# Routed experts run in blocks of their own tokens, from lists in DRAM, with the scan alone between the two FFNs

### What does this kernel compute?

```python
def ffn(flat):                       # 4096 tokens x 256
    probs = softmax(flat @ router_w + router_b)          # 8 experts
    topk_probs, topk_idx = top_k(probs, 2)
    weights = zeros_like(probs).at[arange(T)[:, None], topk_idx].add(topk_probs)
    shared_out = gelu(flat @ sw1 + sb1) @ sw2 + sb2      # hidden width 512
    h1 = gelu(einsum('td,edh->teh', flat, rw1) + rb1[None])
    expert_out = einsum('teh,ehd->ted', h1, rw2) + rb2[None]
    return shared_out + einsum('ted,te->td', expert_out, weights)

def step(carry, inp):                # 8 chunks, one after the other
    mem, surp = carry
    k_c, v_c, th_c, eta_c, beta_c = inp
    grads = grad(loss_fn)(mem)       # through mem_fwd: w0, silu, w1, rms norm
    total = sqrt(sum(sum(g * g) for g in grads))
    clip = minimum(1.0 / (total + 1e-06), 1.0)
    new_surp = eta_c * surp - grads * clip
    return (beta_c * mem + new_surp, new_surp)

x = x + 0.5 * ffn(layernorm(x))
h = layernorm(x)                     # k, v, q and the gates come from h
x = x + mem_fwd(scan(step, h), q(h)) # every token uses the last memory
x = x + 0.5 * ffn(layernorm(x))
```

### What does the change do?

The routed experts no longer run on every tile. In each FFN a first pass over the 8 tiles does the layer norm, the router and the shared expert. VectorE and a few matmuls with a triangle of ones give each token a place in the lists of its two experts, and GpSimd writes its normalised row (272 floats, with weights and token number) there by indirect DMA, 8 per tile. After the last tile, VectorE works out tables (32 steps) for 39 blocks of 256 slots each (4096 x 2 / 256 + 7). The list of an expert is filled up to whole blocks. A block is loaded from DRAM, transposed, put through the two layers of its expert (whose number is loaded into a register) and scaled, and two indirect DMAs of 128 rows add the result to the rows of the tokens in DRAM. Each block's additions wait for those of the block before it. The 8 steps of the scan come between the FFNs, with filler matmuls (`keep_warm`) in their gaps; the application of the memory is threaded with the shared expert only.

```diff
+                    row = eng.value_load(rowi[0:1, b:b + 1], min_val=0, max_val=E * LIST - BT)
+                    if b >= NXG:
+                        eng.wait_ge(bx_ps.sem, bx_ps.at(o - NXG))
+                        eng.wait_ge(bi.sem, bi.at(o - NXG))
+                    src = xg_rows[bass.ds(row, BT), :].rearrange("(s p) x -> p s x", s=SUB)
+                    eng.dma_start(xg[:, b % NXG, :, :], src).then_inc(xg_ld[b % NXG].sem, 16)
...
+            def scatter(ph, t):
+
+                pool.wait_ge(row_ok.sem, row_ok.at(ph * NM + t))
+                event = sc[t % 2]
+                for k in range(2):
+                    for j in range(NT):
+                        pool.indirect_dma_start(
+                            out=xg_rows[:, :],
+                            out_offset=bass.IndirectOffsetOnAxis(ap=sidx[:, t % 2, k, j:j + 1], axis=0),
+                            in_=xrow[:, t % 2, j, :], in_offset=None).then_inc(event.sem, 16)
+
+            def add_blocks(ph):
+
+                for h, s in ((ph, t) for t in range(NM)):
+                    event, value = stored(h, s)
+                    pool.wait_ge(event.sem, value)
+                for b in range(NB):
+                    o = ph * NB + b
+                    if o > 0:
+                        pool.wait_ge(y_add.sem, y_add.at(o - 1))
+                    for s in range(SUB):
+                        pool.wait_ge(by.sem, by.at(o, s + 1))
+                        pool.indirect_dma_start(
+                            out=targets[ph][:, :],
+                            out_offset=bass.IndirectOffsetOnAxis(ap=oidx[:, b, s:s + 1], axis=0),
+                            in_=yb[:, b % NYB, s, :], in_offset=None,
+                            compute_op=ALU.add).then_inc(y_add.sem, 16)
...
+            for t in range(NM):
+                if t + 1 < NM:
+                    ln_rstd(0, t + 1)
+                scatter(0, t)
+            add_blocks(0)
+            for a in range(NM):
+                scan(a)
+            ln_rstd(1, NM)
+            k_rms(NM)
+            for t in range(NM):
+                if t + 1 < NM:
+                    ln_rstd(1, NM + t + 1)
+                if t > 0:
...
+            def blocks(ph):
+                def turn(b):
+                    o = ph * NB + b
+                    pe.wait_ge(xg_ld[b % NXG].sem, xg_ld[b % NXG].at(ph * ((NB - 1 - b % NXG) // NXG + 1) + b // NXG))
+                    if b >= 2:
+                        pe.wait_ge(bx_lo.sem, bx_lo.at(o - 2))
+                    for c in range(DC):
+                        for s in range(SUB):
+                            last = pe.transpose(ps_s[b % 2][:, c * BT + s * 128:c * BT + (s + 1) * 128],
+                                                xg[:, b % NXG, s, c * 128:(c + 1) * 128], ident)
...
+                def hidden(b, e):
+                    o = ph * NB + b
+                    pe.wait_ge(bx_lo.sem, bx_lo.at(o))
+                    if b >= 2:
+                        pe.wait_ge(bg.sem, bg.at(o - 2))
+                    x_hi, x_lo = xgt[:, b % 2, 0, :, :], xgt[:, b % 2, 1, :, :]
...
+                        products(ps_bh[b % 2][c // 2][:, (c % 2) * BT:(c % 2 + 1) * BT], pairs).then_inc(bm1.sem, 1)
+
+                def output(b, e):
+                    o = ph * NB + b
+                    pe.wait_ge(bhl.sem, bhl.at(o))
+                    if b >= 2:
+                        pe.wait_ge(by.sem, by.at(o - 2))
...
+                        pairs = [(sh_h[0:64, :], b2hl[0:64, bass.ds(e * D, D)])]
+                        for c in range(IC):
+                            w = slice(DC * I + c * D, DC * I + (c + 1) * D)
+                            pairs += [(h_hi[:, c, t], we_hi[:, e, w]), (h_hi[:, c, t], we_lo[:, e, w]),
+                                      (h_lo[:, c, t], we_hi[:, e, w])]
+                        products(ps_y[b % 2][:, s * D:(s + 1) * D], pairs).then_inc(bm2.sem, 1)
+
+                def expert(b):
+                    return pe.value_load(expi[0:1, b:b + 1], min_val=0, max_val=E - 1)
+
+                guard((tab_v, tab_v.at(ph)), (acc_ok, acc_ok.at(ph * NM + NM - 1)))
+                now = expert(0)
+                turn(0)
+                turn(1)
+                hidden(0, now)
+                for b in range(NB):
+                    if b + 1 < NB:
+                        after = expert(b + 1)
+                        hidden(b + 1, after)
+                    if b + 2 < NB:
+                        turn(b + 2)
+                    output(b, now)
+                    now = after
...
+            guard((y_add, y_add.at(NB - 1)))
+            for a in range(NM):
+                keep_warm(20)
+                attn_t(a)
+                project(a, 0, 2 * D, lambda j: ps_s[j][:, :])
+                keep_warm(28)
+                transposes(kn[:, :, :], ps_s[2:4], kt_ps, (k_ok, k_ok.at(a)), (p_s, p_s.at(a)))
+                w1_natural(a)
+                z(a, (mem_lo, mem_lo.at(a)))
+                h_t(a)
+                y(a)
...
+                dw1(a)
+                dw0(a)
+                keep_warm(60)
...
             def h_t(a):
-                if not (isinstance(a, int) and a == NM - 1):
-                    act.wait_ge(d2_ok.sem, d2_ok.at(a))
+                act.wait_ge(d2_ok.sem, d2_ok.at(a))
                 for c in range(IC):
                     act.wait_ge(ht_ps.sem, ht_ps.at(a, c + 1))
                     copy(ht_hi[:, c, :], ps_s[c][:, :], H_SCALE).then_inc(ht_h.sem, 1)
...
+            def slots(o, ps):
+
+                step = step_of(slot_v, o)
+                dve.scalar_tensor_tensor(xrow[:, o % 2, :, C_W:C_W + E], prob, 0.5 / (SH * SW), s12,
+                                         ALU.mult, ALU.mult)
+                dve.tensor_scalar(xrow_u[:, o % 2, :, C_T], tokn, float(NT * (o % NM)), None, ALU.add)
+                dve.wait_ge(rk_ps.sem, rk_ps.at(o))
+                where = ps[:, 0:NT * E].rearrange("p (j e) -> p j e", j=NT)
+                step(dve.tensor_tensor(rest, where, over_tiles(runb[:, :], E), ALU.add))
+                step(dve.tensor_tensor(runb[:, :], ps[:, NT * E:(NT + 1) * E], runb[:, :], ALU.add))
+                step(dve.tensor_tensor(s1, s1, rest, ALU.mult))
+                step(dve.tensor_tensor(s2, s2, rest, ALU.mult))
+                dve.tensor_reduce(top, s1, AX.X, ALU.add)
+                step(dve.tensor_reduce(rnk, s2, AX.X, ALU.add))
+                dve.tensor_copy(sidx[:, o % 2, 0, :], top).then_inc(row_ok.sem, 1)
+                dve.tensor_copy(sidx[:, o % 2, 1, :], rnk).then_inc(row_ok.sem, 1)
...
+                def weight(b):
+
+                    o = ph * NB + b
+                    step = step_of(bw, o)
...
+                def output(b):
+                    o = ph * NB + b
+                    if b >= NYB:
+                        dve.wait_ge(y_add.sem, y_add.at(o - NYB))
+                    dve.wait_ge(bi.sem, bi.at(o))
+                    dve.wait_ge(bm2.sem, bm2.at(o))
+                    for s in range(SUB):
+                        dve.tensor_scalar(yb[:, b % NYB, s, :], ps_y[b % 2][:, s * D:(s + 1) * D],
+                                          wslot[:, b % 2, s:s + 1], None, ALU.mult).then_inc(by.sem, 1)
+
+                turned(0)
+                turned(1)
+                weight(0)
+                hidden(0)
+                for b in range(NB):
+                    if b + 1 < NB:
+                        weight(b + 1)
+                        hidden(b + 1)
+                    if b + 2 < NB:
+                        turned(b + 2)
+                    output(b)
...
+            for t in range(NM):
+                router(t)
+                if t + 1 < NM:
+                    ffn_ln(0, t + 1)
+                split_weights(t + 1)
+                shared_low(t)
+                slots(t, ps_s[1])
+                if t + 1 < NM:
+                    ln_low(0, t + 1)
+                accumulate(0, t)
+            split_weights(NU)
+            tables(0)
+            blocks(0)
...
-            experts(1, scan_fill(0, 1, after_update=False))
-            with dve.Fori(2, NM - 1) as M:
-                experts(M, scan_fill(M - 1, M))
-            experts(NM - 1, scan_fill(NM - 2, NM - 1, more=False))
-            a = NM - 1
-            attn_ln(a)()
-            clip_gradients(a - 1)
-            ln_low(1, a)
-            move_memory(a - 1)
-            project_kv(a, before_norm=[lambda: memory_low(a)])
-            k_low(a)
-            w1_natural_low(a)
-            z(a)
-            h_low(a)
-            gate_dots(a)
...
+            for a in range(NM):
+                memory_low(a)
+                attn_ln(a)
+                ln_low(1, a)
+                project_kv(a)
+                k_low(a, kt_hi, kt_lo)
+                w1_natural_low(a)
+                z(a)
+                derivative(a)
+                h_low(a)
+                gate_dots(a)
+                gates(a)
+                backward(a)
+                dyt_low(a)
```

(291 more changed lines are left out.)

890 lines of the change are left out of this document (400 added, 490 removed).

### What does the profiler show before the change?

How to read it: one execution, slowest core, us unless ns; L and a number is a source line. 1 busy time by engine, 2 the same in 40 slices (tenths; PEclk the granted TensorE clock), 3 DMA queues, 4 the chain that set the end, 5 groups by cost and what they waited for, 6 DMA issues and landing times.

```text
span 2190.5 us, 37714 instructions
## 1 busy us (share of the span) xinstructions
PE 2067.3 (94%) x13898; PEld 1378.2 (63%) x13898; DVE 1350.1 (62%) x2956; ACT 1059.0 (48%) x1991; POOL 152.6 (7%) x217
## 2 busy tenths in 40 slices
PE   8999899999998999999986769999999999999999
PEld 5667566666565666666653436767676766666666
DVE  6767477486584783875745545556565555555554
ACT  6655355453553544545532235454545555555553
POOL 0001001001010010010010200000000000000000
PEclk9999999999999999999998889999999999999999
DMA  4200000000000000000000000000000000000000
GB/s 175 73 20 1 1 20 1 21 1 1 21 1 1 20 1 2 20 1 20 1 1 19 1 1 1 12 9 4 15 0 19 0 19 0 19 0 19 0 11 10
DMA packets 6746, 30.85 MB, mean 14 GB/s; under 512 B 736, under 2 KB 992, under 8 KB 5344
## 3 DMA queue, kind: packets, MB, share of 16 engines
q1 hardware_dynamic: 6480, 29.10, 3.8%
q10 hardware_dynamic: 144, 0.10, 0.0%
HBM read 20.81 MB, written 8.39 MB: 13 GB/s over the span
## 4 chain that ended last, share of the span: by engine, by line
PE 77%; DVE 14%; issue 4%; ACT 4%; POOL 1%; DVEq 0%; DMA 0%; ACTq 0%; POOLq 0%
PE ps_h L403 30%; PE ps_y L403 27%; PE ps_s L403 17%; DVE reg_e L1173 2%; PE ps_s L446 2%; DVE hl L943 1%; ACT gel L728 1%; DVE xt L975 1%; DVE d L1153 1%; DVE we_lo L943 1%; DVE d L1150 1%; DVE mem L1237 1%; DVE sur L1234 1%; ACT we_hi L703 1%; ACT reg_a L703 1%
## 5 line engine op out<-in xcount | busy, mean ns | idle before, releaser
L728 ACT ACTIVATE gel<-ps_h,cst 128x512 f32<-128x512 f32 x576 | 394.1, 688 | 535.8 <-PE ps_h L403 511.2
L403 PE MATMUL ps_y<-we_hi,hh 128*128 128x256 f16 x2304 | 628.2, 273 | 1.1 <-DVE xt L975 1.0
L403 PE MATMUL ps_y<-we_hi,hl 128*128 128x256 f16 x2304 | 628.0, 273 | 0.0
L403 PE MATMUL ps_y<-we_lo,hh 128*128 128x256 f16 x2304 | 628.0, 273 | 0.0
L943 DVE SCALAR_TENSOR_TENSOR hl<-gel,hh 128x512 f16<-128x512 f32 x576 | 378.9, 688 | 352.5 <-ACT hh L703 351.7
L403 PE MATMUL ps_h<-fx_hi,we_hi 128*128 (+1 forms) x1152 | 442.5, 384 | 23.5 <-ACT gel L728 12.7
L403 PE MATMUL ps_h<-fx_lo,we_hi 128*128 (+1 forms) x1152 | 440.7, 383 | 0.0
L403 PE MATMUL ps_h<-fx_hi,we_lo 128*128 (+1 forms) x1152 | 440.4, 382 | 0.0
L703 ACT ACTIVATE hh<-gel 128x512 f16<-128x512 f32 x576 | 342.9, 620 | 0.0
L975 DVE SCALAR_TENSOR_TENSOR xt<-ps_y,wacc,xt 128x256 f32 (+1 forms) x512 | 217.6, 476 | 192.5 <-PE ps_y L403 192.5
L403 PEld LDWEIGHTS ps_y<-we_hi,hh 128*128 128x128 f16 x2304 | 226.0, 98 | 36.3 <-issue 3.4
(11 more groups left out here) (209 smaller groups left out, 2130.4 us busy)
## 6 DMA issues: line engine op xcount, KB each, us to landing
reg_a<-w_experts SPq DMA_DIRECT2D x5, 1024.0 KB, 4.9
xt<-x_in SPq DMA_DIRECT2D x8, 512.0 KB, 3.5
reg_b<-w_experts SPq DMA_DIRECT2D x4, 1024.0 KB, 4.8
x_scratch<-xt SPq DMA_DIRECT2D x8, 512.0 KB, 2.6
xt<-x_scratch SPq DMA_DIRECT2D x8, 512.0 KB, 3.6
out<-xt SPq DMA_DIRECT2D x8, 512.0 KB, 2.6
mem<-mem_in SPq DMA_DIRECT2D x1, 1152.0 KB, 11.5
cst<-consts_in SPq DMA_DIRECT2D x1, 768.0 KB, 9.5
```

Of the source, the lines that this page charges most:

```text
L403: last = pe.matmul(out_ap, lhs, rhs, start=(n == 0), stop=(n == len(pairs) - 1))
L728: act.activation(gel[:, c, :], ps_h[c % 2][:, :], ACT.Gelu, scale=1.0 / (SX * SW), bias=cst[:, C_B1 + e * IC + c:C_B1 + e * IC + c + 1])\
```

### What were the times without the change?

| | before |
|---|---|
| time, median of 3 (lowest to highest) | 2191.6 us (2190.76 to 2191.66) |
| span of the profiled execution | 2190.5 us |
| TensorE matmul (PE) busy | 2067.3 us, 94% |
| VectorE (DVE) busy | 1350.1 us, 62% |
| ScalarE (ACT) busy | 1059.0 us, 48% |
| GpSimd (POOL) busy | 152.6 us, 7% |
| chain that ended last, shares | PE 77%, DVE 14%, issue 4%, ACT 4% |

### What was expected?

TensorE sets the pace before; then the opened scan and VectorE's shared-expert passes eat the saving. 20 + 216 + 10 + 281 + 10 + 900 + 30 + 464 + 20 + 281 + 8 = 2240 us, between 2060 and 2400.

### What happened to the run time?

New time over old: 1.0113, so slower.

| | before | after |
|---|---|---|
| time, median (lowest to highest) | 2191.3 us (2190.8 to 2191.7) | 2216.4 us (2215.1 to 2217.4) |
| ratio, 95% interval | 1 | 1.0113 (1.0098 to 1.0127) |
| span of the profiled execution | 2190.5 us | 2213.3 us |
| TensorE busy | 2067.3 us, 94% | 1588.0 us, 72% |
| VectorE, ScalarE, GpSimd busy | 1350.1, 1059.0, 152.6 us | 1098.1, 710.6, 530.0 us |

The kernel is 25 us slower. TensorE lost 479 us of busy time although the filler matmuls (work whose result nobody reads) took 261 us of it after and 42 us before; without them it lost some 700 us. VectorE lost 252 us and ScalarE 348 us. The time went into stretches in which no engine is full.

What follows compares the result with a forecast made beforehand.

Steps and rivals of the forecast that it cites:

- Over 900 us of TensorE's work goes: Expert matmuls: 1500 us before, 167 us for the shared expert and at least 406 us for the blocks after.
- Eight steps of the scan alone at some 900 us: Scan between the FFNs: 101.6 us for the last step before, about 12 us more in a row, eight steps.
- The blocks at 7.2 us: Routed blocks: 5.2 us of matmuls plus transposes, register load and waiting additions; 7.2 us a block, 281 us an FFN.
- The passes with the shared expert as VectorE's: Passes set by VectorE: first 21 us of work, 27 us with waits, 216 us in all; application 40 us of work.
- The application at 58 us a tile: Second-half application: 40 us of work, some 58 us since layer norms, GELU and scatters stand in one line; 464 us.
- start, first pass, tables, first load: Before the first FFN's blocks: 20 us start, 216 us first pass with the shared expert, 10 us tables.
- turn to the scan: Between the first FFN's blocks and the scan: 10 us.
- first application, to the norm of its output: After the scan, before the application with the shared expert: 30 us for the first application.
- last shared expert, tables, first load: Between the application and the second FFN's blocks: 20 us for the last shared expert and tables.
- blocks of the second FFN, tail: End of the kernel: 281 us for the second FFN's blocks, then 8 us.

### Why the prediction came out right

**The main cause.** The change made the kernel 25 us slower because it takes away the dense work under which the scan was hidden. With the dense experts kept and only the scan moved out of them, the kernel took 2664.8 us instead of 2191.3: 473 us for the opened scan. Everything else in the change, routed blocks and lists against dense experts, wins back 448 us (2664.8 - 2216.4). Much of TensorE's work was saved, as the change sets out to do; it was not what time is made of in the scan, nor in the passes with the shared expert.

**Where this stands in time.** In the profiles the last operation of the scan's last norm starts at 1266.9 us before, at 1723.6 with only the scan moved, and at 1386.7 after. What follows takes 923.6, 939.5 and 826.6 us. So against the kernel before the first half lost 120 us and the second won 97. Against the kernel with only the scan moved, routing won 337 us in the first half, but only 113 in the second: there it also opened the application of the memory, which the dense experts had hidden.

**Over 900 us of TensorE's work goes.** The prediction counted 1500 us of expert matmuls before and some 570 after. Too much: without the fillers TensorE's busy time fell by some 700 us. A block took 5.88 us for its two layers, where the least of 5.2 was counted, and 0.44 us of transposes; matmuls at a lower clock count as longer (a first layer of the shared expert, 5.18 us before, took 7.94 us at 1915.6 us, at a granted clock of 0.66). What was right is that even so large a saving doesn't come through.

**Eight steps of the scan alone at some 900 us.** The estimate took the one step that ran alone before, 101.6 us, and added 12 us for the update of the memory and a layer norm that no longer run partly beside it. The steps took 113.7 us, the stage 910 us. This term carried the forecast, size and reason: in the chain after, clipping, update and copies of the new memory take 10.8 us in a row (704.57 to 715.38 us). A step is a chain of over 100 pieces, waits included, over four engines; with 105 more matmuls in each step the kernel even became 23 us shorter, so TensorE's work is not what it is made of.

**The blocks at 7.2 us.** Too dear: 6.32 us, 250 instead of 281 us in the first FFN, as the indirect DMAs that add the results, 1.55 us each on GpSimd with 4.1 us to landing (medians), just fit beside the matmuls. They show only at the end of each FFN, where the additions of the last blocks wait for each other, about 6 us from block to block.

**The passes with the shared expert as VectorE's.** Not so. VectorE was busy for 117 of 180 us in the first pass and for 237 of 500 us in the application, 31 us a tile where 40 were estimated; no engine fills these passes, and waits between engines make their time.

**The application at 58 us a tile.** Too cheap, for a reason that the prediction named without a price of its own: the scatters in one line. Eight of them take 9.9 us of GpSimd, and the operations that the next output needs waited behind them from 1565.9 to 1573.5 us. The period was 66.0 us. With those operations put ahead of the scatters it was 58.5 us and the whole kernel took 2167.5 us, 24 us less than before the change. So the margin is thin: the order of two groups of GpSimd instructions decides on which side of the old kernel the new one comes out.

**The clock.** The prediction had no term for it. The granted clock was 0.86 in the scan and 0.73 in the application, against 0.97 to 1 where experts run densely. Page "TensorE: Matmul & The Clock Gate" of the Trainium skill, in its Part 1, says that 1.2 GHz is the state that an idle array falls back to and that activity releases the full 2.4 GHz; the trace agrees, with 0.50 behind a gap in the backward pass and 1.00 there once fillers close it. The one lone step of the kernel before, from which the price of a step was taken, had gaps of the same kind: the granted clock was 0.86 from 1180 to 1280 us, and eight transposes in its backward pass took 1.98 us, about what they took after the change (1.99). So the cost was in the price without being named. With 105 more fillers in each step it came to 4 us of 114; fillers in the application were not tried.

**The sum.** It came out by terms that erred both ways. By the chain of the profile after (the sum is rounded from the unrounded terms):

| stage | predicted, us | measured, us |
|---|---|---|
| start, first pass, tables, first load | 246 | 222 |
| blocks of the first FFN | 281 | 250 |
| turn to the scan | 10 | 16 |
| eight steps | 900 | 910 |
| first application, to the norm of its output | 30 | 44 |
| application with the shared expert | 464 | 462 (7 x 66.0) |
| last shared expert, tables, first load | 20 | 49 |
| blocks of the second FFN, tail | 289 | 261 |
| sum | 2240 | 2213 |

The loop's 464 us were right by accident: 8 x 58 was taken, and seven periods of 66.0 us came, the eighth tile being part of the rows around it. The blocks and the first pass were 83 us too dear, and the steps, the turn, the first application and the end 59 us too cheap. The direction was right for the reason given, that the opened scan eats the saving; that the total lay within 24 us was partly luck, and so was the direction in part: the wait behind the scatters, which was not in the 58 us a tile, is worth 49 us, about twice the 25 us by which the kernel is slower.

### What carries over to other kernels?

Work that hides another stage is not saved when it is removed; price the hidden stage as a chain by itself, from a place in the profile where it already runs alone, and set that against the saving before cutting matmuls. When the bound moves from an engine's work to waits between engines, the order in each engine's line decides: a small operation that others wait for goes ahead of a batch that nobody waits for yet. And in a chain with gaps, extra work for TensorE can cost nothing and keep its clock up, as long as it doesn't come onto the chain itself. Useful work put there in place of fillers was not tried.

### What did the runs show of the hardware?

An indirect DMA holds GpSimd's line: 0.96 us (median of 128) for a scatter of 128 rows of 272 floats and 1.55 us (median of 156) for one of 128 rows of 256 floats that adds in DRAM, with 0.30 us to the next where it waits for nothing. GpSimd's sum over the partitions, part of the scan's norm, costs little itself (0.40 us), but 5.68 us of "issue" (a wait for nothing that the profile shows) stand before it and 6.98 us behind it. They come in every step anew, 104.6 us over the eight (47.9 and 56.7), and they now lie in the open, where the kernel before paid the same (104.6 us) and hid most of it under dense experts: VectorE waited for the norm in one step, 14.9 us, and now does in all eight, 115.0 us.
